# Output products of two steps issued together; eight PSUM banks shared out as four for scores and two for maxima

**Profiler page.** The page is one execution under the profiler, slowest core; times in us unless marked ns, Lnnn a source line. Parts: engine busy times, 40 slices in busy tenths (PEclk is TensorE's granted clock), DMA queues, the critical chain, the costliest instruction groups (busy, mean ns, idle before and its releaser), DMA issues.

```text
span 236.3 us, 5380 instructions
## 1 busy us (share of the span) xinstructions
PE 218.7 (93%) x1743; PEld 156.9 (66%) x1743; DVE 166.4 (70%) x424; ACT 172.2 (73%) x438; POOL 139.0 (59%) x186
## 2 busy tenths in 40 slices
PE   7689998898999799999999999998999999999973
PEld 7335774565666466776899999985677666675522
DVE  7887876798868987476777766765865776763403
ACT  8656477698777558777877877777787787788851
POOL 6699059543498889345055545565545957884550
PEclk9999999999999999999999999999999999999998
DMA  6999500861323936670011100106932110104101
GB/s 199 309 210 222 144 19 3 124 69 45 98 65 76 131 91 224 181 144 16 0 36 36 36 33 33 44 33 188 165 76 56 28 46 4 44 6 134 46 0 47
DMA packets 31513, 20.44 MB, mean 86 GB/s; under 512 B 13072, under 2 KB 28560, under 8 KB 31488
## 3 DMA queue, kind: packets, MB, share of 16 engines
q1 hardware_dynamic: 29728, 17.43, 32.5%
q0 software_dynamic: 1248, 2.57, 3.6%
q10 hardware_dynamic: 512, 0.13, 0.3%
HBM read 9.74 MB, written 5.13 MB: 63 GB/s over the span
## 4 chain that ended last, share of the span: by engine, by line
PE 69%; DVE 8%; ACT 6%; POOL 4%; DMA 4%; issue 4%; SPq 3%; ACTq 0%; DVEq 0%; POOLq 0%
PE ps L564 15%; PE ps L580 14%; PE ps L541 11%; PE ps L650 9%; PE ps L638 9%; SPq L417 3%; ACT probs L1145 3%; DMA qst<-mT 3%; PE ps L499 2%; PE ps L716 1%; PE ps L503 1%; POOL rstd L1376 1%; PE ps L617 1%; PE ps L656 1%; PE ps L515 1%
## 5 line engine op out<-in xcount | busy, mean ns | idle before, releaser
L1145 ACT ACTIVATE probs<-ps 128x256 f32<-128x256 f32 (+1 forms) x256 | 98.4, 445 | 36.0 <-PE ps L564 33.9
L814 DVE TENSOR_REDUCE mneg<-ps 128x1 f32<-128x320 f32 (+1 forms) x192 | 91.3, 528 | 29.3 <-PE ps L541 28.4
L564 PE MATMUL ps<-qst,kst 97*128 97x256 f32 (+1 forms) x256 | 87.7, 361 | 1.5 <-DMA qst<-mT 0.7
L564 PEld LDWEIGHTS ps<-qst,kst 97*128 97x128 f32 x256 | 47.2, 189 | 36.6 <-ACT probs L1145 20.6
L541 PE MATMUL ps<-kst,qst 96*128 96x320 f32 (+2 forms) x256 | 63.5, 299 | 1.8 <-DVE qst L996 0.8
L1343 POOL TENSOR_SCALAR_AFFINE_SELECT probs<-probs 128x512 f32<-128x512 f32 x48 | 31.3, 652 | 37.0 <-ACT probs L1145 36.4
L541 PEld LDWEIGHTS ps<-kst,qst 96*128 96x128 f32 x256 | 44.7, 190 | 6.7 <-DVE mneg L814 2.3
L580 PE MATMUL ps<-probs,vp 128*32 128x256 f32 (+1 forms) x512 | 47.3, 444 | 0.7 <-POOL probs L1349 0.5
L1349 POOL TENSOR_SCALAR_AFFINE_SELECT probs<-probs 128x512 f32<-128x512 f32 x48 | 31.2, 650 | 18.1 <-ACT probs L1145 18.1
L1354 POOL DMA_INDIRECT f_dram<-ysb,dest x23 | 22.5, 977 | 25.4 <-DVE ysb L925 25.4
L638 PE MATMUL ps<-zT,pool_ws 128*128 (+1 forms) x184 | 24.5, 276 | 0.3 <-ACT khl L1200 0.3
(11 more groups left out here) (144 smaller groups left out, 244.9 us busy)
## 6 DMA issues: line engine op xcount, KB each, us to landing
wall<-in_w_ffn_dram SPq DMA_DIRECT2D x8, 514.0 KB, 7.7
qst<-qhl SPq DMA_DIRECT2D x84, 32.0 KB
kst<-khl SPq DMA_DIRECT2D x9, 256.0 KB, 5.7
xn<-in_x_dram SPq DMA_DIRECT2D x8, 256.0 KB, 2.8
z_dram<-pool_ws SPq DMA_DIRECT2D x1, 1483.5 KB, 17.1
pool_ws<-z_dram SPq DMA_DIRECT2D x1, 1483.5 KB, 7.6
zrow<-f_dram SPq DMA_DIRECT2D x4, 256.0 KB, 3.5
wall<-in_b_dram SPq DMA_DIRECT2D x1, 512.0 KB, 3.7
```

The lines of the kernel that those rows point to most:

```text
L564: nc.tensor.matmul(ps[:, st_bank(n), 0:P * (hi - lo)], kst[0:97, b % 2, g, P * kt:P * (kt + 1)], qst[0:97, u % QRING, P // QB * lo:P // QB ...
L814: nc.vector.tensor_reduce(dst, src, AX.X, ALU.max, negate=True).then_inc(s_max, 1)
L1145: nc.scalar.activation(probs[:, t % RING, j, 0:P * (hi - lo)], ps[:, st_bank(n), 0:P * (hi - lo)], ACT.Exp, scale=SCALE).then_inc(exp_done, 1)
```

**Starting point.**

| what | value |
|---|---|
| time, median of 3 | 237.95 us |
| profiled execution: time, span | 238.06 us, 236.3 us |
| TensorE matmul busy | 218.7 us (93%) |
| VectorE busy | 166.4 us (70%) |
| ScalarE busy | 172.2 us (73%) |
| GpSimd busy | 139.0 us (59%) |
| TensorE's share of the chain that ended last | 69% |
| products, 512 matmuls | 47.3 us |
| scores, 256 matmuls | 87.7 us |
| maxima items, 256 matmuls | 63.5 us |
| maxima reductions, 192, mean of one | 528 ns |
| exponentials, 256, mean of one | 445 ns |

**Task.**

```python
attn = jnp.einsum('bhqd,bhkd->bhqk', q, k) * SCALE
band = jnp.abs(idx[:, None] - idx[None, :]) <= WINDOW        # WINDOW = 128
attn = jnp.where(band[None, None], attn, -jnp.inf)
attn = jax.nn.softmax(attn, axis=-1)
out = jnp.einsum('bhqk,bhkd->bhqd', attn, v)
out = out.transpose(0, 2, 1, 3).reshape(B, S, D_MODEL)
return out @ Wo.T
```

**Change tried.** The products of steps t - 3 and t - 2 are both issued at the end of each odd step t, where the products of step t - 2 stood at the end of every step t. `probs` holds four steps for three, each at its own width. The scores have a ring of four banks for three, the maxima items one of two for three; the waits for banks follow.

```diff
--- before.py
+++ after.py
@@ -61,7 +61,7 @@
     STEPS = UNITS * QT
     LAG = 2
     QRING = 6
-    RING = 3
+    RING = QT
     VW = DH + 1
     VB = 3 * VW
     PAIRS = UNITS // 2
@@ -186,7 +186,7 @@
         kst = sb("kst", [P, 2, G, S], F32R)
         mneg = sb("mneg", [P, 2, 4 * QT])
         mT = sb("mT", [4 * QT, 2, P], F32R)
-        probs = sb("probs", [P, RING, 4, 3 * P])
+        probs = sb("probs", [P, 4 * sum(P * (q_tiles(kt)[1] - q_tiles(kt)[0]) for kt in range(QT))])
         oT = sb("oT", [P, 2, S])
         rden = sb("rden", [P, 2, QT, 4, 2])
         on = sb("on", [P, QT, D])
@@ -237,8 +237,9 @@
         tile_bias = aff.rearrange("p c e -> p (c e)")[:, NS:2 * NS]
         expert = sb("expert", [1, NX], I32)
         ps = ctx.enter_context(nc.psum_tensor("ps", [P, 8, 512], F32))
-        ST, SM, PV, MISC = 0, 3, 6, 7
+        ST, SM, PV, MISC = 0, 4, 6, 7
         RINGS = SM - ST
+        SM_RING = PV - SM
 
         z_dram = nc.dram_tensor("z_dram", (NS * P, ROW), F32, kind="Internal").ap()
         f_dram = nc.dram_tensor("f_dram", (T + NS * P, D), F32, kind="Internal").ap()
@@ -336,6 +337,12 @@
 
         HALF = S // 2
 
+        def probs_of(t):
+            width = [P * (hi - lo) for lo, hi in map(q_tiles, range(QT))]
+            kt = t % QT
+            o = 4 * sum(width[:kt])
+            return probs[:, o:o + 4 * width[kt]].rearrange("p (j q) -> p j q", j=4)
+
         def half(h):
             return slice(HALF * h, HALF * (h + 1))
 
@@ -357,7 +364,10 @@
         ST_MORE = 4 * MAX_STEPS
 
         def st_bank(n):
-            return ST + n % RINGS if n < ST_MORE else ST + n % (2 * RINGS)
+            return ST + (n + 3) % RINGS if n < ST_MORE else ST + (n + 1) % PV
+
+        def sm_bank(n):
+            return SM + (n + 1) % SM_RING
 
         def lhs_v(b, kt, g, j):
             o = (((b % 2) * QT + kt) * H // 2 + g // 2 * 4 + j) * VB + g % 2 * VW
@@ -533,12 +543,12 @@
                         pe.wait_ge(kd_done, u + 1)
                     else:
                         pe.wait_ge(*k_placed_in(b))
-                if n == first_item(FFN_AT) + 1:
-                    pe.wait_ge(y_copied, NS)
-                if n >= RINGS:
-                    pe.wait_ge(s_max, n - RINGS + 1)
+                if n in (first_item(FFN_AT), first_item(FFN_AT) + 1):
+                    pe.wait_ge(y_copied, NS - 1 + n - first_item(FFN_AT))
+                if n >= SM_RING:
+                    pe.wait_ge(s_max, n - SM_RING + 1)
                 for i, h2 in enumerate(head_pairs):
-                    mm = nc.tensor.matmul(ps[:, SM + n % RINGS, w * i:w * (i + 1)],
+                    mm = nc.tensor.matmul(ps[:, sm_bank(n), w * i:w * (i + 1)],
                                           qst[0:96, r, block, 2 * h2:2 * h2 + 2, :],
                                           kst[0:96, b % 2, g, lo:hi], start=True, stop=True)
                 mm.then_inc(s_full, 1)
@@ -554,12 +564,12 @@
                     pe.wait_ge(m_placed[u % QRING], 16 * (u // QRING + 1))
                     if u % G == 0 and b < 2:
                         pe.wait_ge(kst_ones, b + 1)
-                if n < 2:
-                    pe.wait_ge(kd_done, 3 + n)
-                if n == 2:
+                if n in (1, 2):
+                    pe.wait_ge(kd_done, 2 + n)
+                if n == 3:
                     pe.wait_ge(lo_done, 1)
                 if n >= RINGS:
-                    ahead = RINGS if n < ST_MORE + 2 * RINGS else 2 * RINGS
+                    ahead = RINGS if n <= ST_MORE else PV
                     pe.wait_ge(exp_done, n - ahead + 1)
                 nc.tensor.matmul(ps[:, st_bank(n), 0:P * (hi - lo)], kst[0:97, b % 2, g, P * kt:P * (kt + 1)],
                                  qst[0:97, u % QRING, P // QB * lo:P // QB * hi, j, :], start=True, stop=True).then_inc(st_full, 1)
@@ -578,7 +588,7 @@
                     pe.wait_ge(pv_copied, u // 2)
                 for j in range(4):
                     mm = nc.tensor.matmul(ps[32 * j:32 * j + 32, PV, P * lo:P * hi],
-                                          lhs_v(b, kt, g, j), probs[:, t % RING, j, 0:P * (hi - lo)],
+                                          lhs_v(b, kt, g, j), probs_of(t)[:, j, :],
                                           start=(kt == 0 and g % 2 == 0),
                                           stop=(kt == QT - 1 and g % 2 == 1), skip_group_check=True)
                 mm.then_inc(pv_done, 1)
@@ -747,7 +757,8 @@
                         score(t, j)
                         if more and first_item(t) + j < first_item(t + 1):
                             maxima_item(first_item(t) + j)
-                if LAG <= t < STEPS + LAG and not FFN_AT <= t < FFN_AT + LAG:
+                if t % 2 and t > LAG and t != FFN_AT + 1:
+                    weighted(t - LAG - 1)
                     weighted(t - LAG)
 
             pe.wait_ge(exp_done, 4 * STEPS)
@@ -810,7 +821,7 @@
                 k, w = len(head_pairs), hi - lo
                 first = 2 * block + head_pairs[0]
                 dst = mneg[:, u % 2, first:first + k]
-                src = ps[:, SM + n % RINGS, 0:k * w].rearrange("p (s k) -> p s k", s=k)
+                src = ps[:, sm_bank(n), 0:k * w].rearrange("p (s k) -> p s k", s=k)
                 nc.vector.tensor_reduce(dst, src, AX.X, ALU.max, negate=True).then_inc(s_max, 1)
 
             def task(kind, arg):
@@ -1142,7 +1153,7 @@
                 act.wait_ge(st_full, n + 1)
                 if j == 0 and t >= RING:
                     act.wait_ge(pv_done, t - RING + 1)
-                nc.scalar.activation(probs[:, t % RING, j, 0:P * (hi - lo)], ps[:, st_bank(n), 0:P * (hi - lo)],
+                nc.scalar.activation(probs_of(t)[:, j, :], ps[:, st_bank(n), 0:P * (hi - lo)],
                                      ACT.Exp, scale=SCALE).then_inc(exp_done, 1)
 
             def copy_pv(pair):
@@ -1339,13 +1350,13 @@
                 w = P * (hi - lo)
                 last = None
                 if kt > 0:
-                    v = probs[:, t % RING, :, 0:P]
+                    v = probs_of(t)[:, :, 0:P]
                     last = nc.gpsimd.affine_select(out=v, in_=v, compare_op=ALU.is_ge, fill=0.0, base=0,
                                                    pattern=[[0, 4], [1, P]], channel_multiplier=-1)
                     if kt == QT - 1:
                         last.then_inc(p_masked, 1)
                 if kt < QT - 1:
-                    v = probs[:, t % RING, :, w - P:w]
+                    v = probs_of(t)[:, :, w - P:w]
                     nc.gpsimd.affine_select(out=v, in_=v, compare_op=ALU.is_ge, fill=0.0, base=0,
                                             pattern=[[0, 4], [-1, P]], channel_multiplier=1).then_inc(p_masked, 1)
 
```

**Effect.** New time over old: 1.095, so slower.

The changed kernel takes 263.01 us (median of 4 executions, 259.62 to 264.47) against 238.26 us in the same session: a ratio of 1.095, with a 95% interval of 1.0834 to 1.1066. It is slower by 9.5%, far outside the predicted range of 228.5 to 238.8 us.

A forecast was written before the change was run, and what follows sets the result against it. Outside the expert layer TensorE was taken as the bound. Fewer switches save 9.5 us, two maxima banks give back 5 us: net about 4.5 us less, 233.4 us, range 228.5 to 238.8 us.

The forecast's parts named there:

- the price of the two banks: Attention steps: third maxima item waits until the first is reduced; 0.2 us per pair of steps, 5 us given back.
- The rival: Attention steps: busy VectorE delays reductions, TensorE waits; 0.45 us per pair, 12 us, 240.5 us; slower side's chance 0.19.
- The saving of 9.5 us from fewer switches: TensorE, between full-width matmuls and narrow products: about 27 visits fewer count, 0.35 us each, 9.5 us saved.
- The fourth score bank: Scores' ring: should keep ScalarE fed while two steps of products run; no separate size given.

**Why the prediction was wrong.**

- **The main cause is the lost third bank for maxima.** With four banks for scores and two for maxima, and products after every step as before, the kernel took 261.26 us against 238.88, 9.5% more; with three and two and one bank idle, 261.41 us against 239.07, 9.6% more. The changed kernel, with products together as well, takes 263.01 us, by its ratio 9.5% more. So the missing bank alone is enough for the whole loss. In the trace of the changed kernel, idle time ahead of the maxima items that a reduction ended, matmuls and weight loads added up, rises from 2.4 us (5 times) to 50.1 us (91 times).
- **The step that failed is the price of the two banks.** The prediction named the mechanism rightly: with a ring of two, the third item of a step must wait until the first is reduced. It priced this at 0.2 us per pair of steps, 5 us in all. With two maxima banks and products after every step, the kernel lost 22.4 us; 56 of the 64 steps, 28 pairs, have maxima items, so that is 0.8 us per pair, four times as much.
- **Why it is four times as much.** The estimate let the third item start 0.78 us after the first instead of 0.66: 0.35 us until the reduction begins and 0.43 us for the reduction. Measured with two maxima banks, in a step where VectorE does nothing but reductions, it starts 0.90 us after the first. The 0.43 us were a third of three reductions that overlap; one by itself takes 0.49 us, and 0.06 us more pass from its end to the next write of its bank. Then the score behind the delayed item follows after 0.25 instead of 0.15 us. The step takes 2.27 us instead of 1.97, so 0.6 us per pair of such steps, before anything else delays VectorE. And VectorE has other work, in a fixed order: once it waited for ScalarE and split a projection while TensorE stood idle for 1.64 us.
- **Three items in most steps met exactly three banks.** With three, an item waits for the item in the same place of the step before, so VectorE could be most of a step late. With two, the third item waits for the first of its own step, and no block of products lies between the two. This is read from the order of the kernel and fits the waits; what the run with one bank taken away shows is that the third bank matters, not the reading by itself.
- **Length counts too.** Halving the columns of each reduction (mean 345 ns for 532) in the changed kernel brought it from 9.5% above the kernel before to 2.7% (263.01 to 245.86 us by the medians).
- **The rival was the right one, and still too small.** The way to the slower side was VectorE's load with two banks, at 0.45 us per pair and 240.5 us. All of the slower side was given a chance of 0.19. Its argument from VectorE's busy share, 25.29 of 30 us, missed that with a ring this short TensorE waits at a lower share too: after the expert layer, where VectorE was 69% busy in the kernel before (38.92 of 56.4 us), the kernel with two maxima banks takes 8.7 us more for the same stretch (65.1 for 56.4).
- **The saving of 9.5 us from fewer switches does not show as time either.** It was put at 0.35 us for each switch between full-width matmuls and narrow products that goes. With the products together and three banks for each, the kernel took 241.54 to 246.14 us, by its ratio 1.6% more than before (interval 0.8 to 2.4%). Part of the switch is real: in four steps, two double blocks take 1.22 and 1.21 us, the four single ones 0.79, 0.79, 0.57 and 0.57, 0.29 us less. The Trainium skill, TensorEngine Tiling (Array Packing), Key Properties, states that a change of tiling mode drains TensorE; the 0.31 us from the last score to the products, for 0.18 to the next item, agree with it. With the 0.13 us that those two differ by, and half of the 0.29 us, a switch that goes is worth some 0.28 us on TensorE, an estimate from these rows. But a saving on TensorE is a saving in time only if the others keep up. With halved exponentials the loss vanishes (238.71 us with products together, 237.59 with products after every step), so ScalarE's work has a part in it. How is argued and not shown: in one place of the trace with full exponentials ScalarE was idle for 1.15 us around a double block of products, and the eighth score behind it waited 0.32 us for an exponential, but the waits of scores for exponentials did not grow in sum (11.6 us, for 21.2 in the kernel before). Even so no gain is left over the whole kernel: 2.5 us are gained after the expert layer and 3.8 lost before it, where the granted clock had fallen to 0.88 and 0.95.
- **The fourth score bank was expected to keep ScalarE fed.** By itself it brought nothing: four and two banks and three and two take the same time, 261.26 and 261.41 us. The Trainium skill, Perfetto Trace Analysis, Matmul Optimizations, advises to make use of all eight banks; these two runs use eight and seven, and the number in use makes no difference between them. What counts here is whose ring is one short.
- **What stays open:** how much of the 1.6% of the products together is the lower clock. Over whole executions it was 0.969 to 0.992 in that kernel and 0.991 to 1.0 in the kernel before. But in a later session the kernel before, too, had executions down to 0.963 (245.09 us), so a low clock is not peculiar to the products in pairs. At like clocks a part of the loss seems to remain: products together took 241.54 us at 0.992, the kernel before 239.63 us at 0.991 and 240.09 at 0.993. These are single executions, and no run held the clock fixed.

**What to carry to other kernels.**

In this kernel a ring of PSUM banks had to cover the items written in one burst; the reader's mean busy share did not tell what a bank less would cost. Count the items between two rests of the writer, and put down the whole loop of a bank: from the writer's start to the reader's, the read by itself, and the hand back (here 0.35 + 0.49 + 0.06 us). TensorE, with its fixed order, delays all the work behind the item that waits, so a bank taken from one ring for another should be tried by itself, with the freed bank left idle, before the rest of the change is built on it.

**What the runs showed of the hardware.**

The granted clock was less steady than expected. In the changed kernel it was at 1.00 from 56 to 60 us, while TensorE was busy for 2.80 of 4 us, and at 0.59 in the next 4 us, in which matmuls filled all of the time. The product block that stretch began with took 2.14 us to the next score (60.55 to 62.69) where it takes 1.22 at full clock.

```profile
56.00:60.00 4.00, 2.80 (x16) 2.09 (x17) 3.25 (x8) 3.04 (x9) 0.68 (x2) 1.00 0.19 44
60.00:64.00 4.00, 4.00 (x24) 2.25 (x25) 1.91 (x6) 2.31 (x6) 1.22 (x2) 0.59 0.21 48
```

The kernel before has a stretch as empty, 2.67 of 4 us from 80 to 84 us, and its clock stayed at 1.00 in the next 4 us as well (columns: TensorE busy, clock, DMA share, GB/s):

```profile
80.00:84.00 4.00, 2.67 (x22) 1.00 0.64 108
84.00:88.00 4.00, 3.85 (x31) 1.00 0.36 89
```

So a low clock followed the one stretch and not the other, and no run here shows what decides it. Where it follows a stretch of waits, it adds to the time on top of their own length.
